# Scores of a 16-head attention as 64-row products, two at a time in the halves of the array

**Profiler page.** The page is one execution under the profiler, slowest core; times in us unless marked ns, Lnnn a source line. Parts: engine busy times, 40 slices in busy tenths (PEclk is TensorE's granted clock), DMA queues, the critical chain, the costliest instruction groups (busy, mean ns, idle before and its releaser), DMA issues.

```text
span 99.2 us, 1604 instructions; the slowest of 8 cores (96.2 to 99.2 us)
## 1 busy us (share of the span) xinstructions
PE 88.2 (89%) x570; PEld 71.2 (72%) x570; DVE 58.0 (59%) x127; ACT 61.3 (62%) x131; POOL 44.7 (45%) x45
## 2 busy tenths in 40 slices
PE   6979999999999799999989999998899989995900
PEld 2256697795796499999969999996686764762600
DVE  5420144437762568939999989992326544636370
ACT  3310178498899699879859786547415422679640
POOL 3100008999999999999878993000000000000000
PEclk9999999999999999999999999999999999999999
DMA  2999899999999998899871899200000000000001
GB/s 43 158 279 269 254 280 279 329 313 349 322 277 329 300 274 244 254 307 294 339 258 5 250 256 357 76 7 0 0 0 7 0 0 0 0 0 0 0 0 41
DMA packets 7166, 16.74 MB, mean 169 GB/s; under 512 B 1248, under 2 KB 3061, under 8 KB 7160
## 3 DMA queue, kind: packets, MB, share of 16 engines
q1 hardware_dynamic: 6872, 16.32, 53.4%
q10 hardware_dynamic: 288, 0.34, 2.0%
HBM read 16.55 MB, written 0.10 MB: 168 GB/s over the span
## 4 chain that ended last, share of the span: by engine, by line
PE 73%; DVE 8%; ACT 7%; DMA 4%; issue 3%; SPq 1%; DVEq 0%
PE banks L364 48%; DMA row_qk<-in_bias_qk 4%; PE banks L380 3%; PE banks L553 3%; PE banks L477 3%; DVE stats L916 2%; ACT u_hi L739 2%; PE banks L636 2%; PE banks L377 2%; PE banks L482 2%; ACT lnv L732 2%; PE banks L652 1%; PE banks L505 1%; PE banks L662 1%; ACT rstd L734 1%
## 5 line engine op out<-in xcount | busy, mean ns | idle before, releaser
L719 POOL TENSOR_TENSOR u_lo<-u_raw,u_hi 128x704 fp32r<-128x704 f32 (+1 forms) x19 | 34.9, 1865 | 1.6 <-ACT u_hi L739 1.4
L739 ACT ACTIVATE u_hi<-u_raw 128x768 fp32r<-128x768 f32 (+1 forms) x18 | 18.7, 1079 | 0.0
L1011 DVE TENSOR_TENSOR u_lo<-u_raw,u_hi 128x768 fp32r<-128x768 f32 (+1 forms) x9 | 16.8, 1892 | 0.0
L364 PE MATMUL banks<-u_hi,x2T_hi 128*100 128x352 f32 x40 | 13.1, 328 | 0.0
L364 PE MATMUL banks<-u_hi,x2T_lo 128*100 128x352 f32 x40 | 12.9, 324 | 0.0
L364 PE MATMUL banks<-u_lo,x2T_hi 128*100 128x352 f32 x40 | 12.9, 323 | 0.0
L400 PE MATMUL banks<-warm 128*128 128x512 bf16 x30 | 10.1, 457 | 0.9 <-POOL epsb L679 0.9
L364 PE MATMUL banks<-u_hi,hidT_hi 128*100 128x256 f32 x30 | 9.1, 302 | 0.0
L364 PE MATMUL banks<-u_hi,hidT_lo 128*100 128x256 f32 x30 | 8.4, 281 | 0.0
L364 PE MATMUL banks<-u_lo,hidT_hi 128*100 128x256 f32 x30 | 8.4, 279 | 0.0
L854 ACT ACTIVATE hidT_hi<-banks 128x300 fp32r<-128x300 f32 x10 | 4.2, 422 | 5.6 <-PE banks L553 5.6
(11 more groups left out here) (212 smaller groups left out, 183.5 us busy)
## 6 DMA issues: line engine op xcount, KB each, us to landing
u_raw<-in_units SPq DMA_DIRECT2D x10, 704.0 KB, 9.4
u_raw<-in_units SPq DMA_DIRECT2D x10, 384.0 KB, 13.7
wq<-in_wq SPq DMA_DIRECT2D x1, 512.0 KB, 16.8
wo<-in_wo SPq DMA_DIRECT2D x1, 512.0 KB, 6.8
cT<-in_cT SPq DMA_DIRECT2D x1, 261.0 KB, 6.2
qkv_w<-in_qk_w ACTq DMA_DIRECT2D x1, 256.0 KB, 4.5
qkv_w<-in_qk_w SPq DMA_DIRECT2D x1, 256.0 KB, 5.2
qkv_w<-in_v_w SPq DMA_DIRECT2D x1, 256.0 KB, 5.3
```

The source lines that it names most:

```text
L364: done = mm(dst, a, b, start=start and n == 0, stop=stop and n == len(pairs) - 1)
L719: G.tensor_tensor(u_lo[slot][:, piece], u_raw[slot][:, piece], u_hi[slot][:, piece].bitcast(F32), ALU.subtract).then_inc(u_split[part, u % ...
L739: A(u_hi[u % SLOTS][:, cols], u_raw[u % SLOTS][:, cols], ACT.Copy).then_inc(u_split[part, u % SLOTS], 1)
L1011: V.tensor_tensor(u_lo[slot][:, cols], u_raw[slot][:, cols], u_hi[slot][:, cols].bitcast(F32), ALU.subtract).then_inc(u_split[part, u % SL ...
```

**Starting point.**

| what | value |
|---|---|
| three timed runs | 100.46, 100.85, 103.15 us; median 100.85 |
| the profiled execution's own time | 101.2 us |
| its span, slowest core (core 5) | 99.2 us |
| TensorE busy | 88.2 us (89%) |
| VectorE, ScalarE, GpSimd busy | 58.0, 61.3, 44.7 us |
| granted clock of TensorE, core 5 | 0.999 of full speed |
| the scores' stage | 22.1 to 25.6 us of the span |
| transposes and values behind it | 25.6 to 30.7 us |

**Reference program.**

```python
x = _layernorm(x + _L0_attn_ref(x, ...))
x = _layernorm(x + _L0_xattn_ref(x, ctx_1024, ctx_1024, ...))   # the change is here
x = _layernorm(x + _L0_ffn_ref(x, ...))                          # 8 experts and a shared part
x = _layernorm(x + _L1_attn_ref(x, ...))
...
def _L0_xattn_ref(query, key, value, ...):      # H = 16 heads, d = 16, W = 64
    q = apply_rope(q) * d ** (-0.5)
    k = apply_rope(k)
    ...
    scores = jnp.einsum('bhqd,bhqwd->bhqw', q, k_win)
    scores = jnp.where(mask, -jnp.inf, scores)
    ...
    return ctx @ o_w.T + o_b
```

**Modification.** The keys' block of a chunk holds 4 x 100 columns instead of 8 x 100: the upper 64 partitions carry one group of four heads, the lower 64 the other, with the scale and zeros from a new table `heads4`. For each chunk both masks go first, and then two products of 64 rows each, one in each half of the array's rows, into two banks. The copy of the last group of turned exponentials moves from ScalarE to VectorE, the transpose of the first context moves behind the last values, and ScalarE's half casts are put elsewhere.

```diff
-            k1blk = sb("k1blk", [P, G1, QH, S], F32, first_layers)
+            k1blk = sb("k1blk", [P, KC, QH, S], F32, first_layers)
+            heads4 = sb("heads4", [P, QH], F32, first_layers)
...
-            def scores1(u):
-                c = u // 2
+            def masked(u):
                 bank = S1[u][0:S, 0:QH * S]
-                if u == 0:
-                    pe.wait_ge(ld_mask, LD_MASK)
-                    pe.wait_ge(v1_ready, 1)
-                elif u >= 2:
+                if u >= 2:
                     pe.wait_ge(k1_copied, u - 1)
                 mm(bank, identb[0:S, 0:S], maskb[0:S], start=True, stop=False)
+
+            def scores1(c):
+
+                masked(2 * c)
+                masked(2 * c + 1)
                 pe.wait_ge(q1_ready, c + 1)
-                pe.wait_ge(k1blk_ready, c + 1)
-                mm(bank, q1r[:, c], k1blk[:, u], start=False, stop=True).then_inc(s1_ps, 1)
+                pe.wait_ge(k1blk_ready, c + 2)
+                for half in range(2):
+                    rows64 = slice(half * QH * D0, (half + 1) * QH * D0)
+                    mm(S1[2 * c + half][0:S, 0:QH * S], q1r[rows64, c], k1blk[rows64, c], start=False, stop=True).then_inc(s1_ps, 1)
...
-                if u < G1 - 1:
-                    pe.wait_ge(e1T_dve, u + 1)
-                else:
-                    pe.wait_ge(e1T_act, 1)
+                pe.wait_ge(e1T_dve, u + 1)
...
-            for u in range(G1):
-                scores1(u)
+            pe.wait_ge(ld_mask, LD_MASK)
+            pe.wait_ge(v1_ready, 1)
+            for c in range(KC):
+                scores1(c)
...
             values1(2)
+            values1(3)
             context_to_channels(0)
-            values1(3)
             keep_warm("turned1", 1)
...
+            G.tensor_tensor(heads4[:], heads[:, 0:QH], heads[:, QH:HC], ALU.add).then_inc(k1blk_ready, 1)
+            pool.wait_ge(k1blk_ready, 1)
...
-                G.tensor_tensor(k1blk[:, 2 * m:2 * m + 2].rearrange("p g h s -> p (g h) s"),
-                                k1r[:, m].unsqueeze(1).broadcast_to([P, HC, S]),
-                                heads.unsqueeze(2).broadcast_to([P, HC, S]), ALU.mult).then_inc(k1blk_ready, 1)
+                G.tensor_tensor(k1blk[:, m], k1r[:, m].unsqueeze(1).broadcast_to([P, QH, S]),
+                                heads4[:].unsqueeze(2).broadcast_to([P, QH, S]), ALU.mult).then_inc(k1blk_ready, 1)
...
             half_split_hi("gu", 2, 0)
             split_hi("dn", 0)
-            turned_copied(E1T[3], 3, e1T_ps, e1T_act)
             for c in range(KC):
                 act.wait_ge(c1T_ps, c + 1)
                 A(ctx1T[:, c], C1T[c][:, 0:S], ACT.Copy).then_inc(c1T_ready, 1)
-                if c == 0:
-                    half_split_hi("gu", 2, 1)
-                    half_split_hi("gu", 3, 0)
-                else:
-                    half_split_hi("gu", 3, 1)
+                half_split_hi("gu", 2 + c, 1 - c)
...
             inverse_deviation(2)
+            half_split_hi("gu", 3, 1)
...
-            for u in range(G1 - 1):
+            for u in range(G1):
                 turned_copied(E1T[u], u, e1T_ps, e1T_dve)
```

More of the change, by code:

```diff
@@ L193, in build @@
         last = sb("last", [P, D])
-        before = 2 * D + 2 * KC * D + 7 * KC * S + H0 * S + H0 * (D0 + 1) + D
+        before = 2 * D + 2 * KC * D + 7 * KC * S + KC * QH * S + QH + H0 * (D0 + 1) + D
         after = (2 + 3 * QC + FC + 4 * KC) * S + H1 * (D1 + 1) + H1 * D1 + 3 * D
-        sb("rest_of_first_layers", [P, before - after])
+        if before > after:
+            sb("rest_of_first_layers", [P, before - after])
         max0 = sb("max0", [P, KC])
@@ L238, in build @@
         v1_ps, v1_ready, q1_ps, q1_turned, q1_ready = sems("v1_ps v1_ready q1_ps q1_turned q1_ready")
-        s1_ps, s_max, s1_shifted, s1_exp, e1T_ps, e1T_act, e1T_dve = sems(
-            "s1_ps s_max s1_shifted s1_exp e1T_ps e1T_act e1T_dve")
+        s1_ps, s_max, s1_shifted, s1_exp, e1T_ps, e1T_dve = sems(
+            "s1_ps s_max s1_shifted s1_exp e1T_ps e1T_dve")
         c1_ps, c_inv, c1_ready, c1T_ps, c1T_ready, y2_ps, y2_copied = sems("c1_ps c_inv c1_ready c1T_ps c1T_ready y2_ps y2_copied")
```

**Outcome.** Run time went up by 8.3%.

The changed kernel takes 108.98 us (median), the kernel before 100.66 us in the same comparison: a ratio of 1.083, 95% interval 1.074 to 1.092, slower. Every kernel here has some executions in a slower state, with a lower granted clock on some cores: medians are over all executions, ratios and intervals over those outside that state. The profiled execution took 109.2 us, its slowest core 107.1 us.

A forecast was written before the change was run, and what follows sets the result against it. TensorE was taken to set the end. Last scores about 1 us earlier would leave about 0.4 us at the last values and 0.2 to 0.3 us at the end, giving 100.6 us, between 99.9 and 101.2.

The forecast's parts named there:

- The step that failed: Keys' block and expert stage: the narrower block and GpSimd's earlier start lie off the path, since the expert stage is TensorE's.
- two products of 64 rows overlap: Score products: two in the array's halves should overlap, a pair costing 0.8 to 0.9 us instead of 1.35.
- The gain of 0.2 to 0.3 us that I carried to the end: Kernel's end: of last scores about 1 us earlier, 0.2 to 0.3 us remains after the second context copy.
- I had said only that it is not earlier: First score group: not earlier than before, as two masks now stand ahead of it.
- the first transposes 0.7 us earlier: After the first group's exponentials, ending at 24.71 us: the first transposes can start 0.7 us earlier than in the chain.
- not 0.4: End of the last values: about 0.4 us of gain left, after VectorE's maxima delay the first copy the values need.
- the other way that I had named: Slower case: halves hardly overlap, first context's transpose pushes ScalarE's casts back, second context's copy starts 0.3 us later; 101.2 us.

**Why the prediction was wrong.**

The main cause of the slowdown is a collision between GpSimd and VectorE. With the narrower keys' block GpSimd's string of subtractions for the expert weights begins 1.23 us earlier, counted from the query products. By the records it then starts 0.11 us after VectorE's second sum of turned queries, instead of 1.08 us after that sum has ended, and the sum takes 6.77 us instead of 0.26. With GpSimd held back until that sum was done, and all else of the change kept, the kernel took 101.67 us against 101.65 before; with the narrow block alone in the old kernel it took 108.69, and the sum 6.77.

Point by point:

- I forecast 100.6 us, within 2%; it is 108.98, and 1.083 times the time before. The forecast missed in size and direction, and I had given slower by over 2% a chance of 0.02.
- The step that failed: "The narrower keys' block and GpSimd's earlier start lie off the path, since the expert stage is TensorE's." I asked whether somebody waits for GpSimd's results, and nobody does. I didn't ask whom its running keeps out. The old trace had the price: in the expert stage VectorE's own subtractions of 128 x 768 numbers (L1011), also with both inputs in SBUF, took 1.49 to 2.46 us each while GpSimd subtracted, and 0.94 to 0.95 once it had ended. The Trainium skill's page "SBUF — State Buffer", section "Who interferes with whom", states that a VectorE instruction with two SBUF inputs contends with a GpSimd instruction that reads SBUF, and that the second to come is fully blocked until the first ends. The trace agrees on the block: the sum reads both inputs from SBUF and waits; meanwhile GpSimd's pieces keep to about 1.63 us each (6.53 over 4). But the wait isn't one instruction long: it lasted over all four subtractions here, and over one (1.90 us) when GpSimd paused after the first. Why it lasted over all four stays open, as VectorE's own subtractions in the expert stage waited for one each (last section).
- The size of the loss: the layer takes 7.59 us more. Kept busy through the gap by products into an idle bank, TensorE stayed at full clock, and the layer took 1.43 us less; so much is the half clock on these cores, 0.50 of full speed (1.2 of 2.4 GHz) from 30.7 to 34.0 us after 5.6 us of idling. Between that run (18.61 us) and the one with GpSimd held back (12.71 us) lie 5.90 us, the stall itself. That is less than the sum's extra 6.51 us, as VectorE, with GpSimd held back, waits 0.52 us behind the sum for the first pair of products anyway. The last 0.26 us is there without the collision too, and by the trace comes from the new order (below). I had no term for the first two.
- Right: two products of 64 rows overlap. With GpSimd held back, a pair took 23.74 - 22.89 = 0.85 us, against twice 0.67 of the old products, and the records of its passes start in twos, 0.01 us apart; I had said 0.8 to 0.9.
- The gain of 0.2 to 0.3 us that I carried to the end isn't there either. Without the collision the first maximum comes 0.33 us later after the start of the query products than before (23.84 - 20.62 against 23.05 - 20.16), because two masks and a shared pair stand ahead of it; I had said only that it is not earlier. I had the first transposes 0.7 us earlier (the two rows that I took it from give 25.55 - 24.71 = 0.84); they start 0.45 us earlier (25.56 - 20.62 = 4.94 against 25.55 - 20.16 = 5.39). The last values then end 0.12 us earlier (29.26 + 1.71 - 20.62 = 10.35 us against 10.47), not 0.4. And the first context's transpose, now behind all values, makes TensorE wait for its copy before the first output product, with the second context's transpose queued behind that product; the second copy starts 11.69 us after the query products, 0.26 later than before. That is half of the other way that I had named, a second copy 0.3 us later, but by TensorE's order and not by ScalarE's casts, which leave it idle 0.24 us there; and the halves do overlap.

**What to carry to other kernels.**

Making an engine faster also moves what it does next: look in the trace at what the other engines do in the stretch into which its following work will move, and above all at VectorE's operations with two inputs in SBUF beside a string of GpSimd operations. A wait that costs little, here GpSimd's on the turned queries, keeps such a string out of a short operation on the path: 101.67 us with it, 108.98 without. A stall can cost TensorE more than its length: here 5.90 us, and another 1.43 by the clock that fell in it.

**What the runs showed of the hardware that was not expected.**

- The second sum of turned queries was not let in between back-to-back GpSimd subtractions: 6.77 us beside four of them, 1.90 us beside one followed by a pause, 0.26 us beside none. GpSimd's scaling of weights in place (two operations, 1.81 us), which reads SBUF too, did much less: a sum beside it took 0.26 us on all cores of the kernel before, and 0.50 us on three of the eight of the changed kernel.
- That is no general rule. In the expert stage of the kernel before, this subtraction of VectorE's begins while one of GpSimd's runs (39.10 to 40.87 us), and the next one of GpSimd's follows at once by the records:

```profile
40.20 1.49 DVE L1011 TENSOR_TENSOR u_lo<-u_raw,u_hi 128x768 fp32r<-128x768 f32 x1
...
40.82 2.43 POOL L719 TENSOR_TENSOR u_lo<-u_raw,u_hi 128x704 fp32r<-128x704 f32 x1
```

  VectorE's, 0.95 us long without GpSimd, ends at 41.69, 0.82 us behind GpSimd's first; so it waited for that one alone, and GpSimd's next took 2.43 us instead of about 1.7. All 24 such meetings in this trace, on eight cores, and all 24 in that of the changed kernel go this way. The sum that waited for four came within 0.12 us of the start of the first; the others came 0.39 us or more into a subtraction. Whether that makes the difference, no run shows.
- The margin is small. The sum's record starts 0.11 us ahead of GpSimd's first subtraction, and yet it waits; so the earlier start in a record doesn't say who goes first. In one timed execution of the changed kernel one core had a span of 96.7 us and the other seven 103.6 to 106.6, and with the narrow block alone in the old kernel one core again had 96.7 and the others 103.9 to 106.5. That fits a core on which the sum came through in time; there is no trace of either, so this isn't shown.
